# Decoder layer with a routed FFN: keys one pair ahead of queries, two banks for the last query tiles, and a routing chain without other steps inside

**Trace summary.** One profiled execution on the slowest core, in us unless ns is written; L12 is line 12 of the kernel. 1 busy time (PEld: TensorE's weight loads), 2 busy tenths in 40 slices (PEclk: granted clock), 3 DMA queues, 4 the chain that ended last, 5 costly groups with the idle time before them and its releaser, 6 DMA issues. The chain is left out here.

```text
span 730.0 us, 13334 instructions
## 1 busy us (share of the span) xinstructions
PE 592.9 (81%) x4272; PEld 374.3 (51%) x4272; DVE 494.4 (68%) x858; ACT 427.6 (59%) x822; POOL 217.2 (30%) x255
## 2 busy tenths in 40 slices
PE   2567899898999989999886745659999999999720
PEld 1323555554555445554442422358888888887300
DVE  3514776796867968688665628747676767774666
ACT  3133766668666686665855422347777787875132
POOL 2011242242322423233222300143323333320773
PEclk9778999999999999999999786869999999999955
DMA  9001010010100102461002000467999999993575
GB/s 311 1 0 58 1 58 1 16 44 15 57 14 14 43 14 57 151 210 53 6 15 102 7 23 15 165 211 264 329 331 323 323 328 331 319 322 112 162 234 182
DMA packets 32273, 95.35 MB, mean 131 GB/s; under 512 B 5168, under 2 KB 5808, under 8 KB 28528
## 3 DMA queue, kind: packets, MB, share of 16 engines
q1 hardware_dynamic: 26352, 76.31, 31.0%
q0 software_dynamic: 5888, 18.62, 8.2%
HBM read 74.20 MB, written 20.71 MB: 130 GB/s over the span
## 5 line engine op out<-in xcount | busy, mean ns | idle before, releaser
L1017 POOL TENSOR_TENSOR q_e<-q_e,qrec 128x512 f32<-128x512 f32 x64 | 66.7, 1042 | 181.0 <-DVE qrec L876 165.7
L1620 DVE SCALAR_TENSOR_TENSOR w_l<-gu_raw,w_h 128x1024 f16<-128x1024 f32 x52 | 61.4, 1222 | 44.9 <-ACT w_h L1403 43.9
L871 DVE TENSOR_REDUCE qsum<-q_e 128x8 f32<-128x512 f32 x64 | 43.4, 678 | 40.1 <-ACT q_e L660 40.0
L1706 POOL DMA_INDIRECT xg<-x_rows,at_x x52 | 51.1, 983 | 43.0 <-POOL at_x L1703 43.0
L640 ACT ACTIVATE k_e<-pk,kmx 128x512 f32<-128x512 f32 x64 | 44.0, 688 | 23.6 <-DVE kmx L857 23.4
L668 ACT ACTIVATE x_q<-px 128x512 f32<-128x512 f32 x64 | 38.0, 594 | 32.7 <-PE pf L493 25.3
L660 ACT ACTIVATE q_e<-q_e 128x512 f32<-128x512 f32 x64 | 40.3, 630 | 27.8 <-DVE q_e L866 27.8
L1403 ACT ACTIVATE w_h<-gu_raw 128x1024 f16<-128x1024 f32 x52 | 51.8, 1045 | 0.0
L484 PE MATMUL px<-ident,q_e 128*128 128x128 f32 x256 | 42.0, 288 | 10.9 <-POOL q_e L1017 10.1
L649 ACT ACTIVATE k_t<-pk 128x512 f32<-128x512 f32 x64 | 38.3, 598 | 16.3 <-PE pf L456 11.7
L862 DVE TENSOR_REDUCE qmx<-px 128x8 f32<-128x512 f32 x64 | 43.6, 682 | 4.9 <-PE px L476 4.9
(11 more groups left out here) (243 smaller groups left out, 1503.6 us busy)
## 6 DMA issues: line engine op xcount, KB each, us to landing
gu_raw<-wgu_dram SPq DMA_DIRECT2D x26, 1024.0 KB, 6.3
dn_raw<-wdn_dram SPq DMA_DIRECT2D x26, 512.0 KB, 7.8
y_rows<-ysb SPq DMA_DIRECT2D x52, 192.0 KB, 7.4
y_rows<-zero SPq DMA_DIRECT2D x1, 6144.0 KB, 26.7
xt_st<-xt_dram SPq DMA_DIRECT2D x8, 256.0 KB, 2.7
ctx_st<-ctx_dram SPq DMA_DIRECT2D x8, 256.0 KB, 3.5
x_st<-x_dram SPq DMA_DIRECT2D x8, 256.0 KB, 2.9
ctxt_st<-ctxt_dram SPq DMA_DIRECT2D x8, 256.0 KB, 2.6
```

Source lines behind the costliest of these rows:

```text
L871: dve.tensor_reduce(qsum[:, u, :], q_e[:, u % 2, :].rearrange("p (h d) -> p h d", d=XD), AX.X, ALU.add).then_inc(s_qsum, 1)
L1017: pool.tensor_tensor(q, q, qrec[:, u, :].unsqueeze(2).to_broadcast([128, XH, XD]), ALU.mult).then_inc(s_qnorm, 1)
L1620: dve.scalar_tensor_tensor(w_l[:, s, lo:hi], gu_raw[:, s, lo:hi], WS, w_h[:, s, lo:hi], ALU.mult, ALU.subtract).then_inc(s_gul, 1)
L1706: pool.indirect_dma_start(xg[0:LANES, q], None, x2_rows, bass.IndirectOffsetOnAxis(ap=at_x[0:LANES, q:q + 1], axis=0)).then_inc(s_ldx[q], 16)
```

**Starting point.**

- time, median of 3 runs: 728.18 us (723.67 to 730.14)
- profiled execution, its own time: 731.99 us
- its span in the profile: 730.0 us
- mean granted TensorE clock: 0.919
- PE busy: 592.9 us (81%)
- VectorE (DVE) busy: 494.4 us (68%)
- ScalarE (ACT) busy: 427.6 us (59%)
- GpSimd (POOL) busy: 217.2 us (30%)
- first self-attention, alone: to about 50 us
- iterations 0 to 7: about 50 to 410 us
- last pair's drain: to about 437 us
- routing, to the first expert product: 437.5 to 483.2 us
- expert blocks: 483 to 673 us
- gather of results, last norm: to 730 us

**Reference program.**

```python
x = layernorm(x + attention(x))          # 32 query heads, 8 key heads of 16, rope, causal
x = layernorm(x + xattn(x, ctx))         # below
x = layernorm(x + ffn(x))                # below

def xattn(x, ctx):                       # 8 heads; k and q are softmaxed apart, no score matrix
    q = softmax(Wq x, over d of a head) * scale
    k, v = split(Wkv ctx);  k = softmax(k, over n = 512 columns)
    m = einsum('bhdn,bhen->bhde', k, v)
    out = Wout einsum('bhde,bhdn->bhen', m, q) + b_out
    return normalised over the 64 channels * g

def ffn(x):                              # 16 experts of inner size 256, top 4, one shared expert
    scores = sigmoid(x @ gate_w.T) + bias
    topk_w, topk_idx = top_k(scores, 4);  topk_w /= sum(topk_w)
    routed = sum over the 4 of topk_w * (silu(x Wg_e) * (x Wu_e)) Wd_e
    return routed + (silu(x Sg) * (x Su)) Sd
```

**Change tried.** Keys and the context load move ahead by one pair: the walk gets an iteration -1 with the keys of pair 0 and the self-attention of pair 0 in its units (one unit earlier than in the others), and iteration j has the keys and the self-attention of pair j + 1, the queries of pair j, `k_contract` and `k_matrix` of pair j (the latter in unit 6 and not 2) and `final` of pair j - 1. Iteration 7 thus has no keys. Where nothing attends (iterations 7 and 8) the query tiles are computed in `pk` and `px` in turn, and VectorE takes the maximum of a tile before the sum of the tile ahead of it. The splitting of the shared expert's weights into two halves of float16 moves from the routing into unit 3 of iteration 8. In the second program the routing chain has no steps of the shared expert between its own after its first twelve results; what only later readers want (pair count, all owners, slots as integers) stands behind the token table, the owners of the first two blocks are worked out by themselves, and the third weight load waits for the first four gathers. The first four gathers read their indices from a copy made by VectorE.

```diff
-SEL_STEP, PAIRS_STEP, ROWS_STEP, TABLES_STEP = 9, 23, 27, 36
+SEL_STEP, ROWS_STEP, LANE_STEP, TABLES_STEP, PAIRS_STEP = 9, 23, 30, 32, 39
-        pzt = pf[:, 0:256]
+        pzt = [pf[:, 0:256], pa[:, 512:768]]
...
-        def walk(eng, attention, iteration):
-            attention(0)
+        def walk(eng, start, iteration):
+            start()
+            iteration(-1, 2, False, False, False)
             iteration(0, 2, True, False, False)
             iteration(1, 2, True, True, False)
...
+        def a_unit(j, u):
+
+            return u if follows(j) else u + 1
...
         def k_tile(j, u):
 
-            return (j, u - 1) if u >= 1 else (j - 1, 7)
+            return (j + 1, u - 1) if u >= 1 else (j, 7)
...
-                def attention(j):
+                def start():
                     pe.wait_ge(s_wl, 2)
-                    qkv(j)
+                    qkv(0)
                     setup()
...
-                def q_product(j, u):
+                def q_product(j, u, two):
 
                     b, nt = u // 4, u % 4
+                    out = (pk if two and u % 2 else px)[:, 0:512]
                     if nt == 0:
                         pe.wait_ge(s_x1l, 2 * j + b + 1)
-                    if due(8 * j + u):
+                    if two and (j, u) != (PAIRS - 2, 6):
+                        pe.wait_ge(s_qsub, 8 * j + u - 1)
+                    elif due(8 * j + u):
                         pe.wait_ge(s_qsub, 8 * j + u)
...
+                        if not attend and q_runs(j, u, 0, own, prev):
+                            q_product(qj, qu, True)
+                        if q_runs(j, u, 2, own, prev):
                             q_turn(tj, tu)
-                        if keys:
-                            k_product(j, u)
-                        if k_runs(u, keys, prev):
+                        if attend:
+                            k_product(j + 1, u)
+                        if k_runs(u, attend, own):
                             k_turn(*k_tile(j, u))
...
-                        if prev and u == 1:
-                            k_contract(j - 1)
+                        if own and u == 1:
+                            k_contract(j)
+                        if own and u == 6:
+                            k_matrix(j)
...
-                            if u == 2:
-                                k_matrix(j - 1)
-                            if u == 4:
-                                final(j - 1)
+                        if prev and u == 4:
+                            final(j - 1, own)
...
+                        if prev and not own and u == 3:
+                            split_shared()
...
-                        if attend == 2 and u == 7:
+                        if attend == 2 and u == x_unit(j):
                             split_x(j + 2)
...
+                        if own and u == 6:
+                            m_out(j)
...
+                pe.wait_ge(s_shl, 3)
+                sh_products(0)
+                sh_products(1)
                 pe.wait_ge(s_tab, 48)
                 pe.wait_ge(s_route, SEL_STEP)
...
-                pe.wait_ge(s_shl, 3)
-                shared(EARLY)
-
+                sh_turn(0)
+                pe.wait_ge(s_route, ROWS_STEP)
+                sh_turn(1)
+                sh_products(2)
+                sh_products(3)
...
+                turn_x(0, 0)
+                pe.wait_ge(h_zl, len(EARLY))
+                pe.wait_ge(s_ldx[1], 16)
+                turn_x(0, 1)
+                sh_project(2)
+                sh_project(3)
...
+                load_first(0)
+                load_first(1)
+                sp.wait_ge(s_route, PAIRS_STEP)
+                n = pairs_of_blocks(sp)
                 sp.wait_ge(s_gul, 2)
+                sp.wait_ge(s_ldx[2 * SUBS - 1], 16)
+                sp.sem_inc(s_passed_sp, 1)
                 load_gu(2, 0)
...
+                route(1)
+                sh_low(0)
+                sh_low(1)
+                sh_gate(2)
+                dve.wait_ge(s_ids, 1)
+                step(dve.tensor_copy(at_x[0:LANES], pa[0:LANES, 1024:1024 + 2 * SUBS]))
+                step(dve.tensor_copy(ids[0:LANES], pa[0:LANES, 1024:1024 + TILES]))
+                assert steps == TABLES_STEP
+                sh_gate(3)
+                route(2)
+                dve.wait_ge(s_guh, 1)
+                split_gu(0, 0)
+                sh_add(0)
+                sh_low(2)
+                sh_add(1)
+                sh_low(3)
+                dve.wait_ge(s_guh, 2)
+                split_gu(0, 1)
```

More of the change, by code:

```diff
@@ L275, in iteration @@
                         load_xt(j + 2)
-                    load_ct(j)
                     if last < 3:
                         load_x(j + 1)
-                        load_c(j + 1)
+                    if last < 2:
+                        load_c(j + 2)
+                    if last < 3:
+                        load_ct(j + 1)
                 def store_x2(j):
@@ L293, in _ @@
                 load_c(0)
-                load_x(0)
-                load_xt(1)
+                iteration(-1, 1)
                 iteration(0, 1)
@@ L485, in q_turn, with final @@
                     mm.then_inc(s_qtr, 1)
-                def final(j):
+                def final(j, own):
                     pe.wait_ge(s_mts, j + 1)
+                    if own:
+                        pe.wait_ge(s_kxs, j + 2)
+                    elif due(j):
+                        pe.wait_ge(s_score, j)
                     pe.wait_ge(s_xq, 8 * j + 8)
@@ L516, in gate, with iteration @@
                     mm.then_inc(s_gate, 1)
-                def iteration(j, attend, keys, prev, older):
+                def iteration(j, attend, own, prev, older):
                     for u in range(8):
@@ L527, in iteration @@
+                        if k_runs(u, attend, own):
                             k_turn(*k_tile(j, u))
-                        if attend and u == 6:
+                        if attend and au == 6:
                             weigh_values(j + 1, 0)
                             weigh_values(j + 1, 1)
-                        if q_runs(j, u, 0, keys, prev):
-                            q_product(qj, qu)
-                        if attend and u == 4:
+                        if attend and q_runs(j, u, 0, own, prev):
+                            q_product(qj, qu, False)
@@ L558, in iteration @@
                             gate(j - 2)
-                walk(pe, attention, iteration)
+                walk(pe, start, iteration)
             @block.scalar
@@ L698, in score_out, with split_shared @@
                                    scale=-1 / WS).then_inc(s_score, 1)
+                def split_shared():
+                    act.wait_ge(s_ldsh, 16)
+                    for lo, hi in SHARED:
+                        act.activation(sh_h[:, lo:hi], sh_raw[:, lo:hi], ACT.Copy, scale=WS).then_inc(s_shh, 1)
                 def setup():
@@ L704, in setup, with start, iteration @@
                     act.activation(gw_h[:], gw_in[:], ACT.Copy, scale=WS).then_inc(s_seta, 1)
-                def attention(j):
-                    split_x(j)
+                def start():
+                    split_x(0)
+                    split_c(0, 0)
                     setup()
                     act.wait_ge(s_setv, SETM)
[L710 to L725, removed]
+                def iteration(j, attend, own, prev, older):
                     for u in range(8):
@@ L747, in iteration @@
                                 root2(j - 1)
-                        if keys and prev and u == 0:
+                        if own and u == 0:
                             root1(j)
-                        if keys:
-                            k_exp(j, u)
-                        if q_runs(j, u, 0, keys, prev):
+                        if attend:
+                            k_exp(j + 1, u)
+                        if q_runs(j, u, 0, own, prev):
                             q_exp(qj, qu)
-                        if attend == 2 and u == 7:
+                        if attend == 2 and u == x_unit(j):
                             split_x(j + 2)
@@ L779, in _ @@
                     act.activation(wqkv_h[:, c:c + 2, :], w_in[:, c:c + 2, :], ACT.Copy, scale=WS).then_inc(s_wh, 1)
-                walk(act, attention, iteration)
+                walk(act, start, iteration)
             @block.vector
@@ L942, in setup_values, with start, iteration @@
                                           pmean[rows, :].unsqueeze(2).to_broadcast([64, XH, XD]), ALU.subtract).then_inc(s_setv, 1)
-                def attention(j):
+                def start():
                     setup()
-                    rotate(j)
-                    key_blocks(j)
+                    rotate(0)
                     setup_values()
                     dve.wait_ge(s_setv, SETM)
[L950 to L957, removed]
+                def iteration(j, attend, own, prev, older):
                     for u in range(8):
@@ L960, in iteration @@
```

(128 more changed lines are left out.)

358 lines of the change are left out of this document (158 added, 200 removed).

**Forecast.** The prediction took TensorE to bound the expert stage, left alone, and waits between engines, none full, to bound the changed parts. It summed 728 - 9 (pair walk) - 13 (routing) = 706 us, range 694 to 717 us.

**After the run.** The kernel now needs 3.3% less time.

| | before | after |
|---|---|---|
| time, median | 728.31 us (4 runs, 723.67 to 730.14) | 704.54 us (4 runs, 701.64 to 705.68) |
| ratio to before | | 0.967, 95% interval 0.9635 to 0.9704 |
| span of the profiled execution | 730.0 us | 702.5 us |
| mean granted clock of it | 0.919 | 0.933 |

The two profiled spans differ by 27.5 us, the medians by 23.8: the execution profiled before (731.99 us) took longer than each of its four timed runs.

What follows compares the result with a forecast made beforehand.

Steps and rivals of the forecast that it cites:

- the routing: From expert selection to the first gate product: 10 us from a shorter chain and 3 us behind it, 13 us won.
- the walk: The pair walk, from first self-attention to last output: gains about 9 us in all, start losses included.
- the stretch between the selection of the experts and the lane table: Routing chain: 22 us shrink to 12, with 3.5 us of weight splitting moved under the last output product.
- what lies behind: After the lane table: gathers free of the third weight load, minus crowded VectorE splits and adds, bring 3 us.
- two gates and the queue of TensorE: Left in the routing chain beside the table's own steps of about 9 us, giving 12 us together.
- The start: First self-attention with eight key tiles, next qkv product at 38 us; contraction in iteration 0 about 4 us; 7 us lost.
- The middle: Middle iterations: same work; small matrix moved from unit 2 to 6 may save half a microsecond each, 3 us in all.
- Iteration 7: Drain of the walk: units without key tiles go from 3.5 to about 2.5 us with two banks, eight give 8 us.
- the long blocks stay: Iteration 7: the long TensorE blocks between the query tiles were taken to remain as they are.
- Iteration 8: Drain of the walk: the 5.6 us contraction leaves the way of the last query tiles, 5 us won.
- The forecast's way to a slower kernel: Walk: tied keys and pf bank waits cost 4 us in each of eight iterations, 738 us; slower by over 1% 0.03.

**Why the prediction was right, and which of its steps were not.**

The forecast was 706 us (694 to 717) and the kernel took 704.54 us, 23.8 us below before. The total fits; several terms that make it do not.

**The main cause of the 24 us is the routing.** The new second program with the old pair walk took 712.39 us, 16.9 us less than before; the new walk with the old second program took 721.61 us, 7.7 us less. The two add up to the whole. The forecast had 13 for the routing and 9 for the walk: right order, routing too small.

**What in the routing.** The forecast let the stretch between the selection of the experts and the lane table go from 22 us to 12, and gave 3 us for what lies behind. From the start of the last step of the selection (443.28, then 431.07) to the lane table (465.63, then 441.52) the traces have 22.4 us before and 10.4 after, so 11.9 less. The rows of VectorE give the parts: 3.4 us are the splitting of the shared weights, which the walk has taken over; 2.4 are the pair count, the owners of all blocks and the slots as integers, which now stand behind the tables; and 6.1 are the shared expert, whose steps and waits took 7.4 us inside the chain before and take 1.3 now. So the mechanism was right and its price for the splitting too (3.5). The mis-sized term is what is left in the chain: two gates and the queue of TensorE were put at 3 us and took 1.3.

Behind the lane table the stretch to the first expert product went from 17.6 to 14.1 us, so 3.5. The second gathered block is turned 6.5 us after the indices are copied, before 10.5; the gathers follow each other by 1.2 to 1.8 us, before by 2.0 to 3.0. They no longer wait each for a copy of its own, and the third weight load does not come between them; these two were not tried apart. From the turned block to the first expert product it is 0.9 us more, with products of the shared expert in between. Not forecast was that the expert products would start at the full clock (0.49 us for four, 0.82 before), 1.4 us more.

**What the new order asks for.** With the splitting alone put back into the routing, the new kernel took 714.58 us, 10 us more and not 3.5. TensorE stood idle for 10.23 us until the halves were there, then worked through two pairs of shared products, and only behind them came the selection's sums, 11.5 us after the selection was ready. In the new order the splitting is a condition of these sums, as they stand behind what needs it; moving it away is worth more there than in the old order, where it held the chain for 3.4 us. The Trainium skill says of TensorE (PSUM — Partial Sum Buffer, "Engine vs sequencer instructions") that products start and complete in program order; this trace agrees, with the sums at 443.48 us right behind the last shared product.

**The start.** The forecast lost 7 us there: 3 as the first self-attention, with eight key tiles in it, would reach the next pair's product 38 us after its first transposes, and 4 for a contraction that moves into iteration 0. Instead the product came after 32.6 us (35.3 before), and the scaling of that pair's attention result 2.2 us earlier than before (87.89, not 90.13; over all traces 87.0 to 89.7 in five of the new walk, 89.1 and 90.1 in two of the old). The old kernel with nothing but the late split of that pair's tokens moved to the middle of the first self-attention shows what was mis-sized. There the product came after 28.3 us, so the split's delay was worth 7 us in place and the keys cost 4.3. And from the product to the scaling it took 29.9 us, after 31.8, before 32.4: the contraction costs 1.9 and not 4, and behind the idle time the pair's product itself had been 2.5 us slower (1.86 us for its first four, 1.03 in the other two). By the forecast's sum the keys would use up the whole idle time of 6.9 us and 3 us more. They fill places where TensorE had waited at a low clock: its output projection took 5.40 us without them and takes 3.70 with them.

```profile
48.28 3.70 PE L416 MATMUL pa<-wo,o_t 128*128 128x512 f32 x8 [1.13 <-DVE o_t L859]
```

The old idle time is worth about as much as the whole new walk: with that one split moved the old kernel took 717.84 us, 9.1 us below its before, where the new walk by itself brings 7.7 (the intervals of the two overlap). Whether other parts of the change would bring the same on top of it was not tried.

**The middle.** The forecast gave 3 us to the small matrix moved from unit 2 to unit 6. An iteration went from 45.29 to 44.70 us, from scaling to scaling (the same in the other traces of either walk), and the six of them give 3.8 us. The size is right; that it is the matrix was not tried apart, since the matrix of the next pair in unit 2 would overwrite the operand of the output product in unit 4.

**Iteration 7.** The forecast had 8 us from keys gone and from tiles that follow each other by 2.5 us thanks to two banks, and let the long blocks of TensorE between them stay as they are. The iteration went from 41.9 to 36.4 us, so 5.6, or 3.6 against another trace of the old walk (39.9 us). The step that failed is that the long blocks stay: the contraction went from 3.65 to 5.35 us and the output product from 4.87 to 5.89, 2.7 us together. The granted clock over the two blocks was 1.00 and 0.74 before, and 0.68 and 0.61 after; duration times clock is about 3.6 us for each. Outside these two blocks it lost 8.3 us, or 5.9 and 7.2 against the two other traces of the old walk. What lowered the clock in this iteration was not tried. The two banks bring nothing that could be measured: without them the iteration took 36.6 us, and the kernel 705.93 us. They do shorten a tile (2.18 us, not 2.90, where two follow each other), but what they win ahead of the output product of iteration 8 (0.9 us) that product loses (6.50 us, not 5.60).

**Iteration 8.** The forecast took 5 us for the contraction that left it. It lost 0.6 us (26.4 to 25.8). Up to the output product it went from 13.4 to 9.9 us: not all of the 5.6 us of the contraction, as TensorE waits 1.1 to 1.4 us for GpSimd ahead of each of the last transposes, with nothing in between. The output product itself went from 3.65 to 6.50 us, and behind it both have 9.4. Less work in front of it meant a granted clock of 0.56 over the product, where before had 1.00 (over the iteration 0.63 and 0.79). With sixteen products that nothing reads in the idle places, the output product took 3.65 us again at a clock of 1.00, the clock of the iteration was 0.88 and its length 22.3 us; the kernel took 701.59 us, with an interval that overlaps that of the plain change. So some 4 of the expected 5 us were there, and in the change most of them were paid back in clock, a term that the forecast put at nothing. The Trainium skill (TensorE: Matmul & The Clock Gate, "Loop structure matters more than you think") says that dense products keep the engine warm and long waits between them, in its example for DMA, let it go cold; these two traces agree (0.88 and 0.63), with waits for other engines.

**How the errors met.** In the traces start and middle came out 10 us better than forecast (6 won, 4 lost in the forecast) and the routing with its first block 4 better, iterations 7 and 8 7 worse, and the remaining expert blocks 1.4 worse. The profiled execution of before took 731.99 us, 3.7 above the median of its kernel, which the traces' account contains and the timed difference does not. A total within 2 us of the measurement is thus partly luck.

The forecast's way to a slower kernel, new waits for the one pf bank in every iteration, did not come about: the iterations got shorter by 0.6 us each.

**What to carry to other kernels.**

Before work is woven into a serial stretch, look at why the next stretch starts late: one operand split in the wrong place of an in-order engine cost as much here as the rearranged walk won. When independent work is put ahead of a chain's step on an engine that works in order, all that this work waits for becomes part of the chain, at the price of the whole queue and not of the waiting operation (10 us for an operation of 3.5 us here). And where a stretch in which the engines mostly wait for each other loses TensorE work, expect the products that are left to take longer, here up to 1.8 times as long (6.50 us for 3.65); read the granted clock of the stretch before booking the removed work as gain.

**What was not expected of the hardware.**

- The same sixteen products of the output (128x512, float32) took 3.65 us where TensorE had worked up to them, up to 6.50 us where it had been mostly idle (4.96 and 5.60 in two other traces of that order), and 4.87 and 5.89 us in iteration 7 (before and after). Adding 4.8 us of unread products made the kernel's stage 3.5 us shorter.
- The old pair walk needed 435.58 us in one profiled execution and 431.46 in another, which even had the splitting of the shared weights added, and the granted clock of its iteration 7 was 0.88 and 0.96. Differences of 4 us between two traces of this kernel are no evidence by themselves.
